# Two dense expert layers computed by picked pairs, pair results scattered to token order, and ScalarE's tables loaded by hand

## The edit

The two dense expert layers go through `sparse_block` too, with 39 slots each: "relu" with one matmul of 512 columns for both hidden halves, "bias" with the two biases as matmuls of one row, both in plain float32 instead of split parts. In all three, GpSimd scatters each slot's result to the row of its pair, in token order, eight slots behind the gathers, instead of SyncE storing the slot as it is; unused lanes go to spare rows. SyncE then reads the pairs back with two plain loads for each batch. The gather index is ready ahead of the experts' words. The buffers of rows and results go from 4 to 6. ScalarE's tables are loaded by hand: one with exp and tanh at the start, one with exp and ln from the scan on.

```diff
-XGS, YS, HS, XTS = 4, 4, 2, 3
+XGS, YS, HS, XTS, BEHIND = 6, 6, 2, 3, 8
+PAIRS = E8 * B * S // 2
...
-    FFN2[f"w{_e}"] = (2 * 256, lambda i, e=_e: in_turn(i["L2_ffn_wg"][e], i["L2_ffn_wp"][e]))
+    FFN2[f"w{_e}"] = (2 * 256, lambda i, e=_e: side_by_side(i["L2_ffn_wg"][e], i["L2_ffn_wp"][e]))
...
-    FFN3[f"b{_e}"] = (2, lambda i, e=_e: col(i["L3_ffn_b1"][e]))
-FFN3["b2"] = (E8 * P, lambda i: np.broadcast_to(row(i["L3_ffn_b2"]), (P, E8 * P)))
+    FFN3[f"b{_e}"] = (256, lambda i, e=_e: row(i["L3_ffn_b1"][e]))
+    FFN3[f"c{_e}"] = (P, lambda i, e=_e: row(i["L3_ffn_b2"][e]))
...
+    "spare": (SLOTS, lambda: np.arange(P)[:, None] + P * np.arange(SLOTS)),
...
-    "first_row": (B * QT * SLOTS, lambda: np.broadcast_to(np.repeat(P * np.arange(B * QT), SLOTS), (P, B * QT * SLOTS))),
+    "pair_row": (PICKED * SLOTS, lambda: np.broadcast_to(np.repeat(PAIRS + P * np.arange(PICKED), SLOTS), (P, PICKED * SLOTS))),
...
-        self.results = nc.dram_tensor("results", (FULL_SLOTS * P, P), F32, kind="Internal").ap()
+        self.results = nc.dram_tensor("results", (PAIRS + PICKED * P, P), F32, kind="Internal").ap()
...
+            nc.scalar.preload_act_table_set("exp_and_others")
...
         ch.link(vector_top2(dve, ch, k, w("rank")))
+        slots()
         ch.link(dve.tensor_tensor(k.sum[:], k.top[:, :, 0], k.top[:, :, 1], ALU.add))
         ch.link(dve.tensor_scalar(k.sum[:], k.sum[:], 1e-8, None, ALU.add))
         ch.link(dve.reciprocal(k.sum[:], k.sum[:]))
-        ch.link(dve.tensor_tensor(k.t[:], k.sel[0], k.sel[1], ALU.add))
-        ch.link(dve.tensor_tensor(k.t[:], k.g[:], k.t[:], ALU.mult))
-        ch.link(dve.tensor_tensor(flat(net.coef), k.t[:], over(k.sum[:], 2, E8), ALU.mult))
-
-    def scalar(act, between):
+        ch.link(dve.tensor_tensor(k.scale[:].rearrange("p i n -> p n i"), k.top[:], over(k.sum[:], 2, 2), ALU.mult))
...
-    def vector(dve, ch):
+    def vector(dve, ch, slots):
         ch.link(dve.tensor_copy(k.g[:], flat(net.logits)))
         vector_top2(dve, ch, k, w("rank")).then_inc(sem("top_ready"), 1)
         dve.wait_ge(sem("top_ready"), 1)
+        slots()
         dve.wait_ge(sem("turned"), 1)
         ch.link(dve.reduce_max(k.um[0:nb], ps[3][0:nb, :], AX))
         dve.tensor_scalar(k.u[0:nb, :], ps[3][0:nb, :], k.um[0:nb], None, ALU.subtract).then_inc(sem("centred"), 1)
         ch.link(dve.reciprocal(k.us[0:nb], k.us[0:nb]))
         dve.tensor_scalar(k.u[0:nb, :], k.ue[0:nb, :], k.us[0:nb], None, ALU.mult).then_inc(sem("weights_ready"), 1)
         dve.wait_ge(sem("turned_back"), 1)
-        ch.link(dve.tensor_copy(top, ps[4][:, 0:QT * nb].rearrange("p (t c) -> p t c", t=QT)))
-        ch.link(dve.tensor_tensor(k.g[:], k.sel[0], over(k.top[:, :, 0], 2, E8), ALU.mult))
-        ch.link(dve.tensor_tensor(k.t[:], k.sel[1], over(k.top[:, :, 1], 2, E8), ALU.mult))
-        ch.link(dve.tensor_tensor(flat(net.coef), k.g[:], k.t[:], ALU.add))
+        ch.link(dve.tensor_copy(top, ps[3][:, 0:QT * nb].rearrange("p (t c) -> p t c", t=QT)))
+        ch.link(dve.tensor_copy(k.scale[:].rearrange("p i n -> p n i"), k.top[:]))
...
-    def tensor(pe):
+    def tensor(pe, slots):
+        slots()
         pe.wait_ge(sem("top_ready"), 1)
...
     ch.link(dve.tensor_tensor(k.slot[:, :, 0], over(w("lanes")[:, 0:SLOTS], 1, PICKED), over(k.parts[:, 1], 2, SLOTS), ALU.is_equal))
-    for i in range(2):
-        own = slice(B * QT * i, B * QT * (i + 1))
-        last = dve.tensor_tensor(k.slot[:, own, 1], k.slot[:, own, 0], w("first_row").rearrange("p (n s) -> p n s", s=SLOTS), ALU.mult)
-    ch.link(last)
+    ch.link(dve.tensor_tensor(k.slot[:, :, 1], k.slot[:, :, 0], w("pair_row").rearrange("p (n s) -> p n s", s=SLOTS), ALU.mult))
     dve.tensor_scalar(k.slot[:, :, 0], k.slot[:, :, 0], w("row"), None, ALU.mult).then_inc(sem("slots_ready"), 1)
     for j in range(PICKED):
         last = dve.tensor_scalar(k.lane[:, j], w("lanes"), k.parts[:, 0, j:j + 1], None, ALU.is_equal)
         if j % 4 == 3:
             last.then_inc(sem("lanes_ready"), 1)
 
+    dve.wait_ge(sem("index_done"), 1)
+    ch.link(dve.reduce_sum(k.rows[:], index_bank[:, 0:2 * SLOTS].rearrange("p (a s) -> p s a", a=2), AX))
+    ch.link(dve.tensor_copy(k.index[:], k.rows[:]))
+    dve.tensor_scalar(k.index[:], k.index[:], B * S - 1, None, ALU.bitwise_and).then_inc(sem("index_ready"), 1)
+
     ch.link(dve.tensor_tensor(k.over[0:1], over(w("slot0")[0:1], 2, E8), over(k.end[0:1], 1, SLOTS), ALU.is_ge))
     ch.link(dve.reduce_sum(k.expert[0:1], k.over[0:1], AX))
     ch.link(dve.scalar_tensor_tensor(k.expert[0:1], k.expert[0:1], float(E8 - 1), w("octal")[0:1], ALU.min, ALU.mult))
     ch.link(dve.reduce_sum(k.wordsf[0:1], k.expert[0:1].rearrange("p (g k) -> p g k", k=PACKED), AX))
     dve.tensor_copy(k.words[0:1], k.wordsf[0:1]).then_inc(sem("words_ready"), 1)
-    dve.wait_ge(sem("index_done"), 1)
-    ch.link(dve.reduce_sum(k.rows[:], index_bank[:, 0:2 * SLOTS].rearrange("p (a s) -> p s a", a=2), AX))
-    dve.tensor_copy(k.index[:], k.rows[:]).then_inc(sem("index_ready"), 1)
+
+    ch.link(dve.scalar_tensor_tensor(k.free[:], k.rows[:], 0.0, w("spare"), ALU.is_equal, ALU.mult))
+    ch.link(dve.tensor_tensor(k.free[:], k.free[:], k.rows[:], ALU.add))
+    dve.tensor_copy(k.pair_at[:], k.free[:]).then_inc(sem("pairs_ready"), 1)
...
-def sparse_block(net, k, weight, table, hidden, ahead, constants):
+def sparse_block(net, k, route, weight, table, hidden, ahead, constants, store=None):
...
-            for s in range(FULL_SLOTS):
-                sp.wait_ge(sem("y_taken"), s + 1)
-                sp.dma_start(net.results[s * P:(s + 1) * P, :], k.y[:, s % YS, :]).then_inc(net.result_sem[s % YS], 16)
+            for s in range(FULL_SLOTS - YS, FULL_SLOTS):
+                sp.wait_ge(net.result_sem[s % YS], kept(s))
+            for b in range(B):
+                for i in range(2):
+                    sp.dma_start(k.back[:, b, i], pairs_at[b][:, i]).then_inc(net.back_sem[b], 16)
+            if store is None:
+                return
+            out, done = store
+            for b in range(B):
+                sp.wait_ge(sem("x_added"), b + 1)
+                sp.dma_start(out[:, b * QT:(b + 1) * QT, :], x_of(net, b)).then_inc(done, 16)
+            sp.wait_ge(done, 16 * B)
 
         @block.gpsimd
         def _(pool):
             pool.wait_ge(net.rows_sem, stored)
             pool.wait_ge(sem("index_ready"), 1)
-            for s in range(FULL_SLOTS):
-                if s >= XGS:
-
-                    pool.wait_ge(sem("xT_done"), B + s - XGS + 1)
-                pool.indirect_dma_start(k.xg[:, s % XGS, :], None, net.rows, bass.IndirectOffsetOnAxis(k.index[:, s:s + 1], 0)).then_inc(net.gathered_sem[s % XGS], 16)
-            for s in range(FULL_SLOTS - YS, FULL_SLOTS):
-                pool.wait_ge(net.result_sem[s % YS], kept(s))
-            for b in range(B):
-                for t in range(QT):
-                    for i in range(2):
-                        j = B * QT * i + B * t + b
-                        pool.indirect_dma_start(k.back[:, b, t, i, :], None, net.results, bass.IndirectOffsetOnAxis(k.pos_i[:, j:j + 1], 0)).then_inc(net.back_sem[b], 16)
+            for s in range(FULL_SLOTS + BEHIND):
+                if s < FULL_SLOTS:
+                    if s >= XGS:
+
+                        pool.wait_ge(sem("xT_done"), B + s - XGS + 1)
+                    pool.indirect_dma_start(k.xg[:, s % XGS, :], None, net.rows, bass.IndirectOffsetOnAxis(k.index[:, s:s + 1], 0)).then_inc(net.gathered_sem[s % XGS], 16)
+                if s >= BEHIND:
+                    o = s - BEHIND
+                    if o == 0:
+                        pool.wait_ge(sem("pairs_ready"), 1)
+                    pool.wait_ge(sem("y_taken"), o + 1)
+                    pool.indirect_dma_start(net.results, bass.IndirectOffsetOnAxis(k.pair_at[:, o:o + 1], 0), k.y[:, o % YS, :], None).then_inc(net.result_sem[o % YS], 16)
...
+                if relu:
+                    if s >= HS:
+                        dve.wait_ge(sem("h_turned"), s - HS + 1)
+                    dve.tensor_tensor(k.h[:, s % HS], g[:, hidden:2 * hidden], k.t[:, s % 2], ALU.mult).then_inc(sem("h_ready"), 1)
+                    return
...
-                dve.wait_ge(net.back_sem[b], net.back[b] + 16 * 2 * QT)
+                dve.wait_ge(net.back_sem[b], net.back[b] + 16 * 2)
                 for i in range(2):
                     for t in range(QT):
-                        last = dve.scalar_tensor_tensor(x[:, t, :], k.back[:, b, t, i, :], k.scale[:, i, B * t + b:B * t + b + 1], x[:, t, :], ALU.mult, ALU.add)
-                    ch.link(last)
+                        last = dve.scalar_tensor_tensor(x[:, t, :], k.back[:, b, i, t, :], r.scale[:, i, B * t + b:B * t + b + 1], x[:, t, :], ALU.mult, ALU.add)
+                    if i == 0:
+                        ch.link(last)
+                last.then_inc(sem("x_added"), 1)
+                dve.wait_ge(sem("x_added"), b + 1)
...
```

(113 more changed lines are left out.)

## What the kernel has to compute

```python
def _L0_ffn_ref(x, router_w, gate_w, up_w, down_w):      # hidden width 512
    probs = jax.nn.softmax(xf @ router_w.T, axis=-1)
    topk_p, topk_i = jax.lax.top_k(probs, 2)
    topk_p = topk_p / topk_p.sum(axis=-1, keepdims=True)
    # per expert e:
    mask = (topk_i == e).any(axis=-1)
    w_tok = (topk_p * (topk_i == e)).sum(axis=-1)
    mean_w = w_tok.sum() / mask.sum()
    out = out + mask[:, None] * ((silu(xf @ gw.T) * (xf @ uw.T)) @ dw.T) * mean_w

def _L2_ffn_ref(x, router_w, router_b, temperature, wg, wp, wo):   # hidden width 256
    scores = (jnp.einsum('btd,ed->bte', x, router_w) + router_b) / temp
    gates = _sinkhorn(scores)      # 3 times: minus logsumexp over experts, minus logsumexp over tokens
    topk_vals, topk_idx = jax.lax.top_k(gates, 2)
    topk_gates = topk_vals / (jnp.sum(topk_vals, axis=-1, keepdims=True) + 1e-08)
    all_out = jnp.einsum('btef,efd->bted', relu(x @ wg[e]) * (x @ wp[e]), wo)
    return x + sum of the two picked all_out * topk_gates

def _L3_ffn_ref(x, gate_w, w1, b1, w2, b2):              # hidden width 256
    weights, sel = jax.lax.top_k(x @ gate_w, 2)
    weights = jax.nn.softmax(weights, axis=1)            # over the tokens
    # per expert e:
    y = relu(x @ w1[e] + b1[e]) @ w2[e] + b2[e]
    out = out + jnp.sum(weights * (sel == e), axis=-1, keepdims=True) * y
```

## The kernel as it stood

| | before |
|---|---|
| median time | 2305.18 us |
| profiled execution's own time | 2318.19 us |
| its span | 2316.3 us |
| PE busy | 1919.0 us (83%) |
| DVE busy | 1547.5 us (67%) |
| ACT busy | 1019.5 us (44%) |
| POOL busy | 564.8 us (24%) |
| mean granted PE clock | 0.871 |

### Profiler output for the unedited kernel

The page is one execution under the profiler, slowest core; times in us unless marked ns, Lnnn a source line. Parts: engine busy times, 40 slices in busy tenths (PEclk is TensorE's granted clock), DMA queues, the critical chain, the costliest instruction groups (busy, mean ns, idle before and its releaser), DMA issues. The chain is left out here.

```text
span 2316.3 us, 34384 instructions
## 1 busy us (share of the span) xinstructions
PE 1919.0 (83%) x11098; PEld 1222.6 (53%) x11122; DVE 1547.5 (67%) x4151; ACT 1019.5 (44%) x2311; POOL 564.8 (24%) x915
## 2 busy tenths in 40 slices
PE   6698698289988976777767997898899879999898
PEld 3354466145554544333324555786333357877888
DVE  5666654556755767699997664558688766766655
ACT  3255143035644543455532444223477734444333
POOL 0242122521104310288873321101111010000010
PEclk8689699568966987799985997899699879999989
DMA  9321111141104200000014210002311010000000
GB/s 356 84 71 37 41 43 34 35 146 47 54 12 119 64 9 1 0 1 1 0 43 115 48 40 1 1 1 99 103 38 46 19 46 1 1 2 1 2 1 19
DMA packets 70400, 103.19 MB, mean 45 GB/s; under 512 B 13216, under 2 KB 42208, under 8 KB 69072
## 3 DMA queue, kind: packets, MB, share of 16 engines
q1 hardware_dynamic: 37376, 59.33, 7.7%
q0 software_dynamic: 32224, 41.11, 7.2%
q10 hardware_dynamic: 624, 0.54, 0.1%
HBM read 70.59 MB, written 34.89 MB: 46 GB/s over the span
## 5 line engine op out<-in xcount | busy, mean ns | idle before, releaser
L1041 DVE TENSOR_REDUCE m<-banks 128x1 f32<-128x512 f32 (+3 forms) x512 | 272.4, 583 | 89.9 <-PE banks L1205 55.7
L1173 ACT ACTIVATE p<-banks 128x512 f32<-128x512 f32 (+3 forms) x512 | 233.9, 522 | 100.1 <-PE banks L1251 60.0
L1481 DVE TENSOR_REDUCE m<-banks 128x2 f32<-128x308 f32 x384 | 166.5, 475 | 129.5 <-PE banks L1805 74.3
L1203 PE MATMUL banks<-K,Qf 32*128 32x512 f32 (+2 forms) x512 | 181.1, 506 | 13.6 <-PEq L364 8.6
L1249 PE MATMUL banks<-Q,K 32*128 32x512 f32 (+2 forms) x512 | 152.5, 496 | 14.9 <-ACT p L1173 13.0
L3696 PE MATMUL banks<-hc,w_start 128*128 128x512 f32 x256 | 126.4, 616 | 45.6 <-POOL hc L3632 45.6
L1749 ACT ACTIVATE p<-banks 128x512 f32<-128x512 f32 x240 | 132.5, 598 | 61.9 <-PE banks L1856 36.9
L2967 PEld LDWEIGHTS banks<-w_ffn,eh 128*128 128x128 f32 x1120 | 150.7, 197 | 15.7 <-DVE eh L2893 3.7
L3632 POOL TENSOR_TENSOR hc<-sh,cb 128x1024 f32<-128x1024 f32 x64 | 153.1, 2392 | 18.0 <-DVE sh L3599 9.4
L2967 PE MATMUL banks<-w_ffn,eh 128*128 128x128 f32 x1120 | 151.4, 280 | 3.5 <-DVE eh L2893 3.5
L3599 DVE TENSOR_TENSOR_SCAN sh<-banks,dbx 128x512 f32<-128x512 f32 x128 | 149.5, 1209 | 2.7 <-ACT banks L3651 0.6
(11 more groups left out here) (481 smaller groups left out, 4397.3 us busy)
## 6 DMA issues: line engine op xcount, KB each, us to landing
Qf<-stack_q_plain POOLq DMA_DIRECT2D x48, 256.0 KB, 3.0
Qf<-stack_q_masked POOLq DMA_DIRECT2D x32, 256.0 KB, 3.0
K<-stack_k_self POOLq DMA_DIRECT2D x32, 256.0 KB, 3.1
w_ffn<-ffn_dram SPq DMA_DIRECT2D x1, 6144.0 KB, 35.0
stack_q_plain<-q_hi SPq DMA_DIRECT2D x24, 256.0 KB, 3.0
stack_q_masked<-q_hi SPq DMA_DIRECT2D x16, 256.0 KB, 3.0
stack_k_self<-k_hi SPq DMA_DIRECT2D x16, 256.0 KB, 3.6
K<-stack_k_ctx POOLq DMA_DIRECT2D x48, 80.0 KB, 2.7
```

The costliest lines, as they stand in the source:

```text
L1041: ins = dve.reduce_max(k.m[:, t, h:h + 1], bank[:, 0:(t + 1) * P if k.kind == "page" else S], AX)
L1173: nc.scalar.activation(k.p[:, x % PBUFS, q0:S], score_banks[x % 3][:, q0:S], ACT.Exp).then_inc(sem("exp_done"), 1)
L1203: last = pe.matmul(bank[:, 0:width], k.Qf[rows, n % k.nq, t * P:(t + 1) * P], k.K[rows, n % k.nks, 0:width], start=True, stop=True)
L1481: dve.reduce_max(k.m[:, t:t + 2, h], first_banks[c % 3][:].rearrange("p (a k) -> p a k", a=2)[:, :, 0:S2], AX).then_inc(sem("max_done"), 1)
```

## Measured

The edit cost 4.1% of the run time.

The changed kernel takes 2405.7 us (median of 4 runs, 2395.42 to 2412.18) against 2308.43 us before (now also the median of 4 runs): a ratio of 1.041, 95% interval 1.0371 to 1.0449, slower by about 97 us. The forecast was 2299 us with a range up to 2330.

What follows compares the result with a forecast made beforehand. GpSimd's gathers and scatters were taken to bound the second and third expert stages; 15 + 9 - 20, about 4 us saved, plus 1 to 2 us for the scan's table loads, gave 2299 us, range 2274 to 2330.

Steps and rivals of the forecast that it cites:

- The third layer: Third expert stage: 13 + 104 us before, 136 after with GpSimd about 99 of it, about 20 us lost.
- bound by GpSimd: Second and third expert stages: 39 slots, a gather and a scatter each at 1.25 us, 97.5 us, 2.5 us a slot.
- strongest way to a slower end: Expert stages: TensorE, idle a third, gets a lower clock, slots stretch to 3.1 us: 2340 us; slower by over 1% 0.15.
- Idle time and low entry: Clock drops as TensorE idles (prediction), or stays low in the third stage, entered at 0.50 and fed too slowly (rival B).
- The first layer: First expert stage: 32 gathers (40 us) give way to one last scatter and plain loads, about 15 us saved.
- hidden in the slots: First expert stage: gather and scatter, 2.5 us a slot, fit under its slots' 3.1 us.
- The tail: End of the first expert stage: bound by VectorE with about 24 us of adding and norms.
- The second layer: Second expert stage: 173 us against 182 for route and dense work, about 9 us saved.
- the slot plan: Second expert stage, after the picks: 14 us before GpSimd's 97.5 us.
- From the last scatter to the next layer norm: Second expert stage's end: about 6 us to land and load back, 27 us of adding and double norms.
- The Sinkhorn step: Second stage's route: loses table loads, 1.28 us each, and hidden tiles between steps; about 28 us up to the picks.
- the forecast saving of about 6 us: Whole kernel: about 4 us saved over the three expert stages, plus 1 to 2 us for the scan's table loads.

## Looking back

### Why the prediction was wrong

**The main cause.** The change makes the kernel 97 us slower because its third expert layer adds the biases by matmuls that read a single row, and while such matmuls are in the slot loop TensorE is granted half its clock: 0.50 over 174 us, with TensorE busy in 171.9 of them, and slots 4.81 us apart. With nothing changed but the number of rows those matmuls read, 128 instead of 1, the clock was 1.00, the slots were 2.57 us apart, and the kernel took 2306.0 us instead of 2405.7. The other way round, two one-row matmuls added to each slot of the second expert layer, which had run at 1.00, took it to 0.50 and its slots from 2.57 to 5.67 us apart, and the kernel to 2539.8 us in its one run. The third layer went from 128.4 to 245.2 us: 92.9 us of the 116.8 lost went away with the full rows, the other 23.9 are the price of the slots themselves, and the first two layers gained 16.6 and 9.2 us. Plain float32 is not the cause, as the second layer and the third with full rows are in float32 too and ran at 1.00. Why a one-row matmul holds the clock down, the runs don't show.

**The step that failed.** The forecast took the two former dense layers as bound by GpSimd, one gather and one scatter for each of 39 slots at 1.25 us each. That holds for the second layer, but in the third TensorE was the limit: GpSimd waited 2.55 us for a result in each slot. The forecast gave the third layer's bias matmuls no term and their one-row form no effect, without a reason. It did name a lower clock as the strongest way to a slower end, but as coming from idle time, where TensorE was in fact busy 171.9 of 174 us, and priced a slot at 3.1 us and the kernel at 2340. TensorE's own work in such a slot at the full clock is 1.86 us, the distance of results that were not waiting for GpSimd (2198.03 to 2199.89 with full rows):

```profile
2198.03 0.29 DVE L3203 COPY sy<-banks 128x128 f32<-128x128 f32 x1 [1.57 <-PE banks L3346]
...
2199.89 0.29 DVE L3203 COPY sy<-banks 128x128 f32<-128x128 f32 x1 [1.57 <-PE banks L3346]
```

Twice that is 3.72 us, already above the price in the forecast; 4.81 us were measured. In the trace, successive groups of matmuls around the one-row ones start 1.15 us apart where twice the full-clock distance would be 1.06 and 0.86. Why they lose this extra time wasn't tried.

The trace of before could have raised the question. In its first attention stage one-row bias matmuls alternate with full ones, in short runs: from 23 to 27 us, with two of them, the clock is 1.00, but from 38.8 to 43.9 us, with 8 of them among 15 matmul instructions and TensorE busy throughout, it is 0.50. It settles nothing, as TensorE had idled 2 us just before the second run. Matmuls of fewer than 128 rows don't all have the effect: in an attention stage of the changed kernel (1680 to 1740 us) 160 of 375 matmul instructions read 32 rows, TensorE was busy 55.2 of 60 us, and the clock was 1.00. Between 1 and 32 rows, and for fewer one-row matmuls per slot, nothing was tried.

**Idle time and low entry were not the cause.** The third layer with full rows enters its slots at 0.50 and leaves TensorE idle 7 of 40 us later on (busy 32.85), and its clock is 1.00. The Trainium skill (TensorE: Matmul & The Clock Gate, "What's actually happening") says that the clock gate follows how busy the engine has been recently. By that rule a layer with TensorE busy 99% of the time would run at 2.4 GHz; here it ran at 1.2 GHz, so the measurement decides, and the one-row form has to be counted too.

**The first layer: right.** Forecast 15 us saved, as 32 gathers in a row at the end give way to one last scatter and plain loads; the trace shows 16.6 us (212.9 to 196.3). That the scatters are hidden in the slots held: from the first result to the last it took 118.0 us before (281.8 to 399.8) and after (276.9 to 394.9). The tail was VectorE's, which was busy 22.3 us of the last 25.8, against 24 us forecast.

**The second layer: right.** Forecast 9 us saved, 9.2 us in the trace (196.3 to 187.1). Its terms held: the slot plan took 14.4 us from the picks to the index (1410.94 to 1425.34) against 14, and GpSimd was at it for 101.4 us from the first gather (1426.33) to the start of the last scatter (1527.70) against 97.5 us, as a scatter takes 0.99 us where a gather takes 0.95, and one scatter took 3.07 us. From the last scatter to the next layer norm it took 33.5 us against 33. The Sinkhorn step without its table loads and hidden tiles is 6.98 us, from one exp to the next, where it was 10.5. Before, and then after:

```profile
1432.99 0.31 ACT L2514 ACTIVATE t<-g 128x128 f32<-128x128 f32 x1 [0.43 <-DVE g L2483]
1433.32 1.28 ACT L2516 ACT_TABLE_LOAD   x1
...
1443.49 0.31 ACT L2514 ACTIVATE t<-g 128x128 f32<-128x128 f32 x1 [0.43 <-DVE g L2483]
```

```profile
1385.86 0.31 ACT L2520 ACTIVATE t<-g 128x128 f32<-128x128 f32 x1 [4.60 <-DVE g L2491]
1386.52 0.22 ACT L2522 ACTIVATE rm<-sum 128x16 f32<-128x16 f32 x1 [0.35 <-DVE sum L2493]
...
1392.84 0.31 ACT L2520 ACTIVATE t<-g 128x128 f32<-128x128 f32 x1 [2.21 <-DVE g L2491]
```

After, exp at L2520 and ln at L2522 have no table load between them. The Trainium skill (ScalarE: Activation LUTs, "Table sets: the hidden batching unit") says that one set holds both exp and ln, and the trace agrees. With the table loads changed alone the kernel before took 2303.6 us against 2308.7, 5 us, which the interval of the ratio (0.9957 to 1.0003) doesn't tell from none; in its trace the second layer was about 6 us shorter. So of the 9.2 us only about 3 are left for the slots in place of dense work.

**The third layer: 24 us lost even at the full clock.** The forecast said 20 us lost to GpSimd's pace and to adding and storing after the last slot. With full rows the layer takes 152.3 us against 128.4 dense, 23.9 us lost. GpSimd was at it for 102.9 us, from its first gather (2176.38) to the start of its last scatter (2279.26), against about 99 forecast. So without the loss of the clock the forecast saving of about 6 us (to 2299 us) stands beside 2.7 us measured (2306.0 against 2308.7), which its interval, 0.9961 to 1.0009, doesn't tell from none. With the third layer left dense and the other two by slots, the kernel took 2288.3 us, ratio 0.992 (0.989 to 0.995): by slots this layer costs more than it saves even at the full clock.

### What to carry to other kernels

Read the rows of each new matmul form, not only its columns: a bias added by a one-row matmul in a steady loop can halve the clock for all the others, and zero-filled rows that made it a full one gave the clock back here. Look at the granted clock of a stretch beside TensorE's busy share; busy throughout at 0.50 was a clock problem here, as the same work with full rows and at the full clock took 1.86 us of a slot of 2.57. Before dense work is replaced by gathered rows, price the engine that issues the gathers and scatters per slot against the matmuls that go away; here 2.56 us a slot paid off in one layer by little and in the other not at all.

### What the runs showed of the hardware that was not expected

- One-row matmuls among full ones held the granted clock at 0.50, with TensorE busy in 171.91 of 174 us; the same matmuls with 128 rows, 127 of them zero on one side, went with a clock of 1.00. One-row matmuls added to a loop that ran at 1.00 brought it to 0.50 over its whole length. Matmuls that read 32 rows, 160 of 375 in a stretch of 60 us, went with 1.00.
- One scatter issued beside a VectorE instruction of 2.28 us took 3.07 us instead of 0.99; the two were seen together once in the trace, and no run takes them apart:

```profile
1440.92 2.28 DVE L3229 TENSOR_TENSOR x<-x,xn 128x2048 f32<-128x2048 f32 x1
1441.01 3.07 POOL L3177 DMA_INDIRECT results<-sy,pair_at  x1 [0.30 <-DVE sy L3203]
```
